# Spreading a shared expert over the last attention stage, and filling TensorE's first waits, in a fused cross-attention and mixture-of-experts kernel

## What was changed

The shared expert's first 12 blocks are laid out by hand among the last attention steps, the routing and the slots; the last four (`LATE` and on) are computed behind the slot tiles, and VectorE adds their chunk there. Four of the eight blank tiles are issued by ScalarE, between its `relu_shared` steps. GpSimd's last sorts are cut in halves around the two last `rstd`. VectorE takes `slots` ahead of `prob_groups` in the last sequence, and some first steps later. TensorE transposes the identity into an unused bank in four of its first waits (`keep_clock`). The read-back is given to SyncE for six sequences and to ScalarE for two.

The diff, cut to its core:

```diff
@@ -317,8 +317,9 @@
-        PROJECT_AT, YT6_AT, PLACES5_AT, ROUTER6_AT, YT7_AT, ROUTER7_AT, PLACES7_AT = 0, 1, 1, 2, 4, 5, 7
         LAG = 3
+        LATE = SH - HB
+        SUM_BANK = [4, 5, 4, 7]
@@ -352,13 +353,14 @@
-            sp.wait_ge(zero_out, 1)
-            nc.sync.dma_start(xs_d[E * R:E * R + E * P, :].rearrange("(j p) d -> p j d", p=P), blank[:, E:ZT, :]).then_inc(zero_in, 16)
-
             for b in range(B):
...
                     load_keys(craw[b % 2], b + 2, ctx_in[b % 2])
+                if b == 0:
+                    sp.wait_ge(zero_out, 1)
+                    nc.sync.dma_start(xs_d[E * R:E * R + E * P, :].rearrange("(j p) d -> p j d", p=P),
+                                      blank[:, E:ZT, :]).then_inc(zero_in, 16)
                 if b > 0 and b + 1 < B:
@@ -372,7 +374,7 @@
             sp.wait_ge(tails, 1)
-            for e in range(E):
+            for e in range(E // 2):
                 r = sp.value_load(taili[0:1, e:e + 1], min_val=0, max_val=E * R)
@@ -388,8 +390,8 @@
                 sp.wait_ge(scattered[u], 16 * ((SLT - u + YW - 1) // YW))
-            for c in range(NC):
-                nc.sync.dma_start(expert_rows(2 * c), expert_rows_d(2 * c)).then_inc(eo_in[c], 16)
+            for b in range(B - 2):
+                nc.sync.dma_start(expert_rows(b), expert_rows_d(b)).then_inc(eo_in[b // 2], 16)
             for c in range(NC):
@@ -455,10 +457,10 @@
-            def sort_rows(b):
+            def sort_rows(b, halves=(0, 1)):
                 pool.wait_ge(slots_out, b + 1)
-                for s in range(2):
+                for s in halves:
                     for k in range(TOPK):
@@ -482,8 +484,6 @@
             gp.memset(epad[:], 0.0)
-            ch.step(gp.memset(blank[:], 0.0))
-            gp.iota(blank[:, :, DST].bitcast(U32), pattern=[[P, ZT]], base=TOPK * T, channel_multiplier=1).then_inc(zero_out, 1)
             for u in range(YB):
@@ -503,6 +503,8 @@
             add_value_bias(1)
+            ch.step(gp.memset(blank[:], 0.0))
+            gp.iota(blank[:, :, DST].bitcast(U32), pattern=[[P, ZT]], base=TOPK * T, channel_multiplier=1).then_inc(zero_out, 1)
@@ -518,10 +520,12 @@
                     gp.tensor_tensor(Ws[:, 1, :], Wsraw[:, 1, :], Ws[:, 0, :].bitcast(F32), ALU.subtract).then_inc(w_split, 1)
-            sort_rows(B - 4)
+            sort_rows(B - 4, (0,))
             rstd(B - 2)
+            sort_rows(B - 4, (1,))
+            sort_rows(B - 3, (0,))
             rstd(B - 1)
-            sort_rows(B - 3)
+            sort_rows(B - 3, (1,))
             sort_rows(B - 2)
@@ -612,12 +616,6 @@
-            attn_out(B - 2)
-            prob_groups(2 * B - 1, (0, 1))
-            normedT(B - 3)
-            logits(B - 3)
-            attn_out(B - 1)
-
             def relu_shared(n):
@@ -625,19 +623,35 @@
-            for n in range(SH):
+            def fill_tail(e):
+
+                act.wait_ge(tails, 1)
+                r = act.value_load(taili[0:1, e:e + 1], min_val=0, max_val=E * R)
+                nc.scalar.dma_start(xs_d[bass.ds(r, P), :], blank[:, e, :]).then_inc(zero_in, 16)
+
+            attn_out(B - 2)
+            prob_groups(2 * B - 1, (0, 1))
+            relu_shared(0)
+            normedT(B - 3)
+            relu_shared(1)
+            logits(B - 3)
+            relu_shared(2)
+            normedT(B - 2)
+            attn_out(B - 1)
+            relu_shared(3)
+            logits(B - 2)
+            relu_shared(4)
+            relu_shared(5)
+            normedT(B - 1)
+            relu_shared(6)
+            logits(B - 1)
+            relu_shared(7)
+            for n in range(8, LATE):
                 relu_shared(n)
-                if n == YT6_AT:
-                    normedT(B - 2)
-                if n == ROUTER6_AT:
-                    logits(B - 2)
-                if n == YT7_AT:
-                    normedT(B - 1)
-                if n == ROUTER7_AT:
-                    logits(B - 1)
-                if n == SH - LAG - 1:
-                    act.wait_ge(tables, 1)
-                    e0 = experts(act, 0)
+                fill_tail(n - 8 + E // 2)
+
+            act.wait_ge(tables, 1)
+            e0 = experts(act, 0)
@@ -659,10 +673,12 @@
+            for n in range(LATE, SH):
+                relu_shared(n)
             for u in range(YW):
                 act.wait_ge(scattered[u], 16 * ((SLT - u + YW - 1) // YW))
-            for c in range(NC):
-                nc.scalar.dma_start(expert_rows(2 * c + 1), expert_rows_d(2 * c + 1)).then_inc(eo_in[c], 16)
+            for b in range(B - 2, B):
+                nc.scalar.dma_start(expert_rows(b), expert_rows_d(b)).then_inc(eo_in[b // 2], 16)
@@ -781,19 +797,29 @@
+            def keep_clock(n, k=6):
+
+                for _ in range(n):
+                    tr(ps[:, k, 0:P], ident[:], ident[:])
+
             pe.wait_ge(consts, 2)
+            keep_clock(14)
             keysT(0)
...
             queriesT(0)
-            pe.wait_ge(setT_out, 5)
+            keep_clock(6)
+            pe.wait_ge(wqT_out, 1)
+            pe.wait_ge(setT_out, 3)
             mm(ps[:, 0, 0:2 * KD + 1], wqT[:], wk2T[:], start=True, stop=True).then_inc(setM, 1)
             mm(ps[:, 1, 0:1], wk2T[:, 0:2 * KD], cols[:, BQ:BQ + 1], start=True, stop=True).then_inc(setM, 1)
+            pe.wait_ge(setT_out, 4)
             mm(ps[:, 2, 0:1], bqrep[:], cols[:, BK:BK + 1], start=True, stop=True).then_inc(setM, 1)
...
             queries(0)
+            keep_clock(4)
             pe.wait_ge(vrep_out, 1)
@@ -815,10 +841,14 @@
                     turns(2 * b - 1, (2, 3))
+                if b == LAST:
+                    pe.wait_ge(slots_out, b - 3)
                 if b >= 3:
...
                     keysT(b + 1)
+                if b == 0:
+                    keep_clock(12, 7)
                 scores(2 * b + 1)
@@ -834,67 +864,75 @@
+            def up(n):
+
+                c, j = n // HB, n % HB
+                pe.wait_ge(yT_out, 2 * c + 2)
+                wait(pe, relu_out, n - 3)
+                xs, w = slice(c * CH, (c + 1) * CH), slice(j * P, (j + 1) * P)
+                mm(ps[:, j, :], Ws[:, 0, w], xTh[:, xs], start=True, stop=False)
+                mm(ps[:, j, :], Ws[:, 0, w], xTl[:, xs], start=False, stop=False)
+                mm(ps[:, j, :], Ws[:, 1, w], xTh[:, xs], start=False, stop=True).then_inc(up_done, 1)
+
+            def down(n):
+
+                c, j = n // HB, n % HB
+                k = SUM_BANK[c]
+                if j == 0 and c >= 2:
+                    pe.wait_ge(shared_out, c - 1)
+                pe.wait_ge(relu_out, n + 1)
+                if j == 0:
+                    mm(ps[:, k, :], ones[1][0:2, :], sb2hl[:].rearrange("p t d -> p (t d)"), start=True, stop=False)
+                for t in range(CH // P):
+                    last = mm(ps[:, k, t * P:(t + 1) * P], sh[j][:, t * P:(t + 1) * P], w2s[:, j, :],
+                              start=False, stop=(j == HB - 1 and t == CH // P - 1))
+                last.then_inc(down_done, 1)
+
+            pe.wait_ge(w_split, 1)
+            pe.wait_ge(sb2_out, 1)
+
             places(B - 4)
...
             project(B - 2)
-            normedT(B - 3)
+            up(0)
             turns(2 * B - 1, (2, 3))
             pe.wait_ge(slots_out, B - 3)
+            normedT(B - 3)
+            up(1)
+            up(2)
+            attend(B - 1, 0, 6)
             router(B - 3)
-            attend(B - 1, 0, NKT)
-
-            def up(n, xs):
-
-                j = n % HB
-                wait(pe, relu_out, n - 3)
-                w = slice(j * P, (j + 1) * P)
-                mm(ps[:, j, :], Ws[:, 0, w], xTh[:, xs], start=True, stop=False)
-                mm(ps[:, j, :], Ws[:, 0, w], xTl[:, xs], start=False, stop=False)
-                mm(ps[:, j, :], Ws[:, 1, w], xTh[:, xs], start=False, stop=True).then_inc(up_done, 1)
-
-            def down(n):
-
-                c, j = n // HB, n % HB
-                if j == 0:
-                    wait(pe, shared_out, c - 1)
-                pe.wait_ge(relu_out, n + 1)
-                if j == 0:
-                    mm(ps[:, 4 + c % 2, :], ones[1][0:2, :], sb2hl[:].rearrange("p t d -> p (t d)"), start=True, stop=False)
-                for t in range(CH // P):
-                    last = mm(ps[:, 4 + c % 2, t * P:(t + 1) * P], sh[j][:, t * P:(t + 1) * P], w2s[:, j, :],
-                              start=False, stop=(j == HB - 1 and t == CH // P - 1))
-                last.then_inc(down_done, 1)
-
-            pe.wait_ge(w_split, 1)
-            pe.wait_ge(sb2_out, 1)
-            for n in range(SH):
-                c = n // HB
-                if n % HB == 0:
-                    pe.wait_ge(yT_out, 2 * c + 2)
-                up(n, slice(c * CH, (c + 1) * CH))
-                if n >= LAG:
-                    down(n - LAG)
-                if n == PROJECT_AT:
-                    project(B - 1)
-                if n == YT6_AT:
-                    pe.wait_ge(lg_out, B - 2)
```

(169 more changed lines are left out.)

## The program it belongs to

```python
def reference(x, ctx_512, ...):
    # x (8, 256, 128), ctx_512 (8, 1601, 64), all float32
    def _L0_xattn_ref(query, key, value, Wq, bq, Wk, bk, Wv, bv):
        q = query @ Wq + bq
        k = key @ Wk + bk
        v = value @ Wv + bv
        return softmax(q @ k.T) @ v          # per sequence; no scaling

    def _L0_ffn_ref(hidden_states, ...):     # 8 experts, hidden size 512, top 2
        normed = hidden_states * rsqrt(mean(hidden_states**2) + 1e-08) * norm_weight
        shared = maximum(normed @ sw1 + sb1, 0.0) @ sw2 + sb2
        probs = sigmoid(normed @ router_w.T)
        scores, idx = top_k(probs, 2)
        w = scores / (sum(scores) + 1e-06)
        routed = sum over the two experts e of w_e * (maximum(normed @ ew1[e] + eb1[e], 0.0) @ ew2[e] + eb2[e])
        return shared + routed

    x = x + _L0_xattn_ref(_layernorm(x), ctx_512, ctx_512, ...)
    x = x + _L0_ffn_ref(_layernorm(x), ...)
    return x
```

## Baseline

| What | us |
| --- | --- |
| Median time (3 runs, 253.84 to 255.18) | 253.89 |
| Time of the profiled execution | 253.94 |
| Its span | 252.2 |
| TensorE busy in it | 219.2 (87%) |
| TensorE busy in 120 to 126 us, at a mean granted clock of 0.65 | 4.11 of 6.00 |
| TensorE busy in 126 to 132 us, at 0.78 | 6.00 of 6.00 |
| TensorE busy in 150 to 156 us, at 1.00 | 6.00 of 6.00 |
| The 26 matmuls of line 750 for an earlier sequence (from 47.26, in two parts) | 1.45 + 1.88 |
| TensorE's last slot-tile matmul ends at | 236.5 |

### One profiled run, no edit

One profiled execution on the slowest core, in us unless ns is written; L12 is line 12 of the kernel. 1 busy time (PEld: TensorE's weight loads), 2 busy tenths in 40 slices (PEclk: granted clock), 3 DMA queues, 4 the chain that ended last, 5 costly groups with the idle time before them and its releaser, 6 DMA issues.

```text
span 252.2 us, 5624 instructions
## 1 busy us (share of the span) xinstructions
PE 219.2 (87%) x1604; PEld 174.5 (69%) x1604; DVE 164.7 (65%) x574; ACT 133.0 (53%) x335; POOL 115.5 (46%) x188
## 2 busy tenths in 40 slices
PE   0879799999999999988699999999999999999500
PEld 0644466666666666665567888999999999999400
DVE  1498866768987878784745673167676766766335
ACT  2216785857575757566124343367667667667100
POOL 3820740252558584828447570035444545445500
PEclk9997999999999999999689999999999999999965
DMA  5999006362404020301031122232223222321186
GB/s 162 356 298 281 6 1 194 106 196 101 130 24 153 24 87 11 99 7 40 18 102 37 41 82 67 55 83 67 65 70 85 66 74 69 78 63 34 42 272 228
DMA packets 23713, 25.06 MB, mean 99 GB/s; under 512 B 4026, under 2 KB 18187, under 8 KB 23683
## 3 DMA queue, kind: packets, MB, share of 16 engines
q1 hardware_dynamic: 20596, 18.83, 25.7%
q0 software_dynamic: 2272, 4.72, 5.7%
q10 hardware_dynamic: 814, 1.15, 1.3%
HBM read 17.84 MB, written 6.85 MB: 98 GB/s over the span
## 4 chain that ended last, share of the span: by engine, by line
PE 70%; DVE 9%; DMA 7%; SPq 3%; POOL 3%; ACT 3%; issue 3%; ACTq 0%; POOLq 0%; DVEq 0%
PE ps L915 14%; PE ps L929 14%; PE ps L750 10%; PE ps L715 10%; PE ps L733 6%; PE ps L864 3%; PE ps L683 3%; DVE mx L1010 2%; DMA eo<-expert_out_scratch 2%; DMA craw<-in_ctx_dram 2%; PE ps L903 2%; DVE pT L1021 2%; POOL sorted_scratch L463 2%; SPq L376 2%; DVE mx L1013 1%
## 5 line engine op out<-in xcount | busy, mean ns | idle before, releaser
L531 POOL DMA_INDIRECT expert_out_scratch<-ysw,xg x39 | 37.3, 957 | 50.3 <-DVE ysw L1213 50.0
L463 POOL DMA_INDIRECT sorted_scratch<-yr,sloti x32 | 31.7, 990 | 27.9 <-DVE sloti L1097 20.5
L929 PE MATMUL ps<-W,hT 128*128 x312 | 41.3, 276 | 0.2 <-issue 0.2
L915 PE MATMUL ps<-tx,w 128*128 128x128 f32 x312 | 41.2, 275 | 0.0
L1220 DVE TENSOR_SCALAR hT<-ps,bT 128x128 f32<-128x128 f32 x78 | 23.8, 347 | 25.9 <-PE ps L915 25.4
L929 PEld LDWEIGHTS ps<-W,hT 128*128 128x128 f32 x312 | 38.0, 192 | 0.4 <-issue 0.3
L915 PEld LDWEIGHTS ps<-tx,w 128*128 128x128 f32 x312 | 37.9, 192 | 0.0
L715 PE MATMUL ps<-cT,q 64*128 64x512 f32 (+2 forms) x128 | 29.2, 566 | 3.7 <-ACT probs L556 3.5
L566 ACT COPY pT<-ps 128x512 f32<-128x512 f32 (+2 forms) x48 | 23.4, 545 | 14.1 <-PE ps L733 13.9
L733 PE MATMUL ps<-ident,probs 128*128 128x128 f32 x208 | 30.3, 279 | 0.3 <-ACT pT L566 0.3
L652 ACT ACTIVATE hT<-ps,bT 128x128 f32<-128x128 f32 x78 | 24.4, 363 | 11.3 <-PE ps L915 11.3
(11 more groups left out here) (181 smaller groups left out, 354.5 us busy)
## 6 DMA issues: line engine op xcount, KB each, us to landing
W<-in_L_ffn_ew_dram SPq DMA_DIRECT2D x16, 256.0 KB, 5.4
craw<-in_ctx_dram SPq DMA_DIRECT2D x8, 384.0 KB
cpv<-in_ctx_dram SPq DMA_DIRECT2D x8, 384.0 KB
xg<-sorted_scratch SPq DMA_DIRECT2D x39, 66.0 KB, 2.0
eo<-expert_out_scratch SPq DMA_DIRECT2D x4, 256.0 KB, 4.8
eo<-expert_out_scratch ACTq DMA_DIRECT2D x4, 256.0 KB, 5.4
out_dram<-xa SPq DMA_DIRECT2D x4, 256.0 KB, 2.6
xa<-in_x_dram SPq DMA_DIRECT2D x1, 768.0 KB, 6.5
```

Of the source, the lines that this page charges most:

```text
L463: gp.indirect_dma_start(xs_d, bass.IndirectOffsetOnAxis(sloti[b % 2][:, s, k:k + 1], 0), yr[b % YB][:, s, k, :], None).then_inc(sorted_in[ ...
L531: gp.indirect_dma_start(eo_d, bass.IndirectOffsetOnAxis(xg[t % XG][:, DST:DST + 1].bitcast(U32), 0), ysw[t % YW][:], None).then_inc(scatte ...
L915: last = mm(ps[:, 1 + 2 * (t % 2) + j // 2, (j % 2) * P:(j % 2 + 1) * P], w1[t % 3][:, j * P:(j + 1) * P], tx[t % 2][:], start=True, stop= ...
L929: last = mm(ps[:, 5 + t % 2, 0:D], hT[t % 2][:, j, :], W[:, e[-2], H + j * P:H + (j + 1) * P], start=(j == 0), stop=(j == HB - 1))
```

## Forecast, written ahead of the run

TensorE was taken to bound the kernel (87% busy), slowed or starved in three stretches. The terms were 3 + 4 + 1.8 - 1 - 0.8 = 7 us gained, so 246.9 us, range 242.5 to 251.

## Measured

The edit cost 0.83% of the run time.

The changed kernel took a median of 255.8 us (253.41 to 257.15, nine runs), the kernel before 253.91 us (252.08 to 255.18, nine runs) beside it. The ratio is 1.0083, 95% interval 1.0045 to 1.012: slower by 0.8%. The forecast was 246.9 us. Medians are taken over all executions of a kernel; a ratio and its interval leave out those more than 1.5% above the kernel's quickest, so that a ratio can differ a little from the quotient of the medians.

A forecast was written before the change was run, and what follows sets the result against it.

The forecast's parts named there:

- Start: First scores groups and small matmuls at half speed: identity transposes keep the clock up, about 3 us gained.
- Filled waits around the last attention step: Last attention step: shared-expert blocks fill TensorE's waits, where 26 attend matmuls take 5.36 us against 1.45 + 1.88 earlier.
- Counts 4 us earlier: End of routing: counts, at 144.27 before, come about 4 us earlier, then held by the chain from last attention to route.
- Counts to first tile: Counts to first slot tile: two queues for blank writes and four blocks fewer cut 15.8 us to 14, gaining 1.8.
- Fallen clock at the first tiles: Ahead of the first slot tile: TensorE idles some 4 us and the clock may fall, 1 us taken off.
- Tail: Behind the slot tiles: four blocks (6.8 us) fit before the adds; the extra add costs about 0.8 us.
- strongest way to no gain: Clock falls ahead of last normed transposes and first tile, warm-up transposes don't raise it: 255.5 us; chance of slower 0.05.

## Afterwards

### Why the prediction was wrong

The kernel got slower by 0.8% where a gain of 2.8% was forecast. The main cause: filling TensorE's waits did move the end of the attention 3.6 us forward, but the change made new waits of 2.4 and 3.4 us further on, in which the clock falls, and a longer tail. The first wait, with the slow blocks behind it, ate the 4 us that the second queue for the blank tiles and the moved blocks saved; the slow first tiles (1.75 us) and the tail (2.65 us) took 4.4 us more. And the 3 us forecast for the start didn't come in most executions. With identity transposes in just those two waits the slow blocks and tiles were gone: behind the start the trace took 202.1 us, against 205.7 in the changed kernel and 204.9 before, and the kernel took 252.04 us (four runs) against 254.68 for the kernel before on that chip.

- **Start: forecast 3 us, by identity transposes that keep the clock up.** Wrong. In the quickest execution the two scores groups took 1.64 and 1.67 us instead of 2.81 and 3.14, and the third began 4.9 us earlier. Even there only 1.4 us were left at the second sequence's context product: moved VectorE steps made TensorE wait 2.33 us, and the next group ran at half clock (2.59 us instead of 1.59). All five traces with the transposes have this wait and a slow group behind it (2.59 to 3.15 us). In the other four that context product began at 48.57 to 49.90 us, against 47.26, 48.36 and 49.09 in the three traces with the first steps unchanged. Two of the four show the clock falling in a wait of about 2 us for a setup load, the other two a low clock with a wait of 0.70 us or none there. In three of them the transposes ahead of the first scores took 1.49 and 1.06 us in the path. I had counted them as free and the clock as sure. With all first steps alone the kernel took 254.36 us against 254.68, over a range of 7.4 us; without the transposes 254.99 against 254.31. The Trainium skill, "TensorE: Matmul & The Clock Gate", section "What's actually happening", says that the number of slow matmuls at a kernel's start differs from run to run. The traces agree: behind the same 14 transposes the first four key transposes took 0.66 or 0.67 us in four of them and 1.11 in one.
- **Filled waits around the last attention step.** Right: 26 matmuls in 1.45 + 1.88 us instead of 5.36, and with the wait ahead of them 3.6 us in all, near the 4 forecast for the counts. It is the same 78.75 to 78.77 us in each of the five kernels that have it.
- **Counts 4 us earlier.** Wrong, and the largest single miss: measured from the second sequence on they came 0.35 us later (97.36 against 97.01). I named GpSimd's `rstd` behind two sorts and didn't price it: it started 3.0 us late, TensorE waited 2.4 us, and the blocks behind it ran at a granted clock of 0.5. Transposes in that wait brought the counts 3.2 us forward with the wait's end where it was, which shows the clock's share. That the sorts made the wait is read from the order of work in the trace; no run changed it.
- **Counts to first tile: 14 us, a gain of 1.8.** Under-sized: 11.8 us instead of 15.8, a gain of 4.0, since the ScalarE fills cost less (issued at 146.26 to 149.98, 1.2 us apart). With the counts late this only restored the old distance: last context product to first tile 30.41 us, against 30.45 before. The next limit stands close behind: with both waits filled the last blank write no longer ended the wait, but GpSimd's last sort, and the first tile came 6.5 us after its issue.
- **Fallen clock at the first tiles: 1 us.** Right in kind, too small: 1.75 us. It went with the wait, filled or closed (76.58 and 76.41 us).
- **Tail: 0.8 us.** Wrong: 2.65 us. I took the late chunk for free because TensorE idled there, and looked at its one VectorE add, which indeed came in time; I gave the other division of the read-back no price at all. What grew was the read-back: the second chunk's rows landed 8.4 us after the first issue, and from that issue to the end it took 15.0 us instead of 12.4. With the chunk back ahead of the tiles 1.6 of the 2.65 us went, and the 1.06 that stayed are put down to the six-to-two division, all that still differed there (one trace each). With the read-back divided as before and the chunk behind the tiles none went. TensorE busy alone, on the kernel before, left the stretch at 12.4 us. The traces point to ScalarE, which has the late chunk's activations to do and issues its loads 1.15 us behind SyncE: the three traces with that delay took 15.0 to 15.3 us, and the one with the late chunk but both queues issued together took 13.15, at 387 to 397 GB/s where the changed kernel had 242 to 283. No run tested the delay alone, so it stays open. In that one trace the last scatter landed 1.6 us later, so its whole tail was still 18.04 us.

The forecast's strongest way to no gain was that the clock falls in the waits ahead of the last normed transposes and of the first tile, while the warm-up doesn't raise it: 255.5 us. The clock did fall in both, and 255.8 was measured. That its number is so close is in part luck, since it had no longer tail in it. All slower outcomes had been given 0.05.

What else stays open. From the second sequence on the changed kernel's trace is 0.8 us slower than the one before, but traces of the old code there differ by up to 1.4 us, and the medians differ by 1.9. The rest I put on the start, whose traces differ by 4 us, but that is argued and not shown: only one execution of each kernel has a trace. The same holds for the changed kernel without its first steps and transposes, which was 0.6% faster than before by the ratio of its five runs while its stretches behind the start are those of the changed kernel.

### What to carry to other kernels

Work moved into an idle engine's wait is worth what the wait cost, clock included; but ask at once where the engine waits next, because the slack only moves on, and a new wait of 2.4 us cost 3.2 us more here in slow matmuls behind it. Transposes that keep the clock up pay in a wait that is long in every execution; in one that depends on when a load lands they can run slowly and stand in the path. Before a block is moved behind the main loop, look at what else runs there: an idle engine isn't an idle stretch if transfers end it, and an engine that gets work there may issue its own transfers later.

### What the runs showed of the hardware

- Waits of TensorE of 2.0, 2.33, 2.40 and 3.40 us were each followed by work at half clock, and a wait of 1.07 us at 15 us in the changed kernel's trace was not (1.67 us for the group behind it). The length alone doesn't decide: a wait of 2.57 us ahead of the first tile, behind 22 identity transposes, was followed by work at a granted clock of 1.00.
- Behind the same 14 identity transposes at the start (3.11 to 3.25 us) and a wait of 0.29 to 0.61 us, the first four key transposes took 0.66 or 0.67 us in four traces, but 1.11 us in the one of the kernel with both later waits filled. So the raised clock at the start was not sure even without a late load.
- Eight loads of 256 KB, issued together on two queues, ran at 350 to 410 GB/s once under way. In the changed kernel, where ScalarE's two were issued 1.15 us behind SyncE's first, the rate fell to 229 to 265 GB/s for some 2 us, also while TensorE and ScalarE were idle.
